# Inverting a gate on four partitions, ranks after the slots, diagonals ahead of the experts and a four-four split of the last sums, in a fused adaLN, attention and mixture-of-experts block

## The edit

- The gate gb is inverted once, as 4 x 256 values on four partitions, and TensorE spreads each row over 128 partitions through PSUM, two batches at a time; before, VectorE inverted it spread, 128 x 256 for each batch. The division of x by gb of batches 0 and 1, their shared activations and the first shared down product move ahead of the last batch's routing on each engine. TensorE adds x / gb in the shared down product, with the identity.
- The ranks leave the routing of each batch and are computed once, after the slots. A row carries its token's address only; the rank is counted where the rows are read, by an is_lt in place of an is_equal in the same operation.
- The diagonals are 16 in place of 20 and are made by ScalarE ahead of the experts, not in the last trip. Its exponential moves ahead of two of the shared sigmoids.
- At the end TensorE sums four tiles and VectorE four, GpSimd multiplies VectorE's four by the gate, and VectorE the others. The filling matmuls (SPIN) are 8 in place of 4 and stand behind the identity products.
- The planes are laid out by partition, so that each partition's 8 rows of a plane are 8 KB in one piece, where they were four pieces of 2 KB. The last plane is still read in four parts.

Declarations, the path for tokens beyond an expert's capacity and unchanged lines are left out.

```diff
-SCALED = (0, 3, 6)
-SUMMED = (1, 2, 4, 5, 7)
+SCALED = (0, 2, 4, 6)
+SUMMED = (1, 3, 5, 7)
 DIAGS = len(SUMMED) * TOPK
-SPIN = 4
-COMBINED = (0, 1, 3, 2, 4, 6, 5, 7)
+SPIN = 8
+TAIL_UNIT = float(B * T)
...
         over = sb("over", [P, NT, TOPK])
         slot_i = sb("slot_i", [P, TILES, TOPK], I32)
-        inverse_gate = sb("inverse_gate", [P, B, D])
...
-            contrib_rows = contrib_dram.rearrange("(k b p n) d -> k b p n d", k=TOPK, b=B, n=NT)
-            planes = contrib_dram.rearrange("(k b p n) d -> k p b n d", k=TOPK, b=B, n=NT)
+            contrib_rows = contrib_dram.rearrange("(k p b n) d -> k b p n d", k=TOPK, b=B, n=NT)
+            planes = contrib_dram.rearrange("(k p n) d -> k p n d", k=TOPK, p=P)
             def load_plane(k):
                 if k < TOPK - 1:
-                    sp.dma_start(contrib[:, k, :, :].rearrange("p (b n) d -> p b n d", n=NT), planes[k]).then_inc(plane_loaded[k], 16)
+                    sp.dma_start(contrib[:, k, :, :], planes[k]).then_inc(plane_loaded[k], 16)
                 else:
...
                 sp.wait_ge(returned[(last_user + k) % XRING], 16 * NH * ((last_user + k) // XRING + 1))
                 load_plane(k)
             out_tiles = out.rearrange("b (n p) d -> (b n) p d", p=P)
-            for i, n in enumerate(COMBINED):
-                sp.wait_ge(out_ready, i + 1)
-                sp.dma_start(out_tiles[n], res[:, n, :]).then_inc(stored, 16)
+            for b in range(B):
+                sp.wait_ge(sum_gated, b + 1)
+                sp.dma_start(out_tiles[SUMMED[b]], res[:, SUMMED[b], :]).then_inc(stored, 16)
+                sp.wait_ge(acc_gated, b + 1)
+                sp.dma_start(out_tiles[SCALED[b]], res[:, SCALED[b], :]).then_inc(stored, 16)
             sp.wait_ge(stored, 16 * TILES)
...
+            def spread_inverse(first):
+                pe.wait_ge(gate_inverted, 1)
+                pe.wait_ge(relu_done, B)
+                if first:
+                    pe.wait_ge(base_gated, first)
+                else:
+                    pe.wait_ge(consts, 8)
+                for i in range(2):
+                    pe.matmul(two(b_sim)[:, i, :], batch_row[:, first + i, :], inverse_gate[:, :],
+                              start=True, stop=True).then_inc(inverse_spread, 1)
...
                     pe.wait_ge(gated_done, B)
                 if b >= 2:
                     pe.wait_ge(base_ready, b - 1)
-                for n in range(NT):
-                    mm = pe.matmul(o[:, n, :], sh_act[:, b % 2, n * P:(n + 1) * P], shd[:, :], start=True, stop=True)
+                pe.wait_ge(base_gated, b + 1)
+                for n in range(NT):
+                    pe.matmul(o[:, n, :], sh_act[:, b % 2, n * P:(n + 1) * P], shd[:, :], start=True, stop=False)
+                    mm = pe.matmul(o[:, n, :], ident[:, :], res[:, NT * b + n, :], start=False, stop=True)
                 mm.then_inc(sh_down_mm, 1)
...
             logits_of(2)
             pe.wait_ge(sh_loaded, 48)
             shared_up(0)
+            spread_inverse(0)
             prefix(2)
             earlier_of(2)
             shared_up(1)
             tp_xn(3)
             logits_of(3)
+            spread_inverse(2)
+            shared_down(0)
             prefix(3)
             earlier_of(3)
             pe.wait_ge(earlier_ready, B)
             pe.matmul(counts_out, ones[:, :], earlier[:, B % 2, :], start=True, stop=True).then_inc(counts_mm, 1)
-            shared_down(0)
             shared_down(1)
             shared_up(2)
...
             down(E - 1, UNROLL - 1, n_ahead[-1 - AHEAD])
+            pe.wait_ge(eo_ready, E)
+            for i, n in enumerate(SUMMED):
+                pe.matmul((b_q, b_k, b_v, b_o)[i][:, 0:D], ident[:, :], res[:, n, :], start=True, stop=False)
             for i in range(SPIN):
                 pe.matmul(b_sim[:, 0:D], ident[:, :], rows[:, 0, 0:D], start=True, stop=True)
             pe.wait_ge(diag_ready, DIAGS)
-            pe.wait_ge(eo_ready, E)
...
-                    mm = pe.matmul((b_q, b_k, b_v, b_o, b_in)[i][:, 0:D], diag[i][:, k, :], contrib[:, k, n, :],
+                    mm = pe.matmul((b_q, b_k, b_v, b_o)[i][:, 0:D], diag[i][:, k, :], contrib[:, k, n, :],
                                    start=False, stop=(k == TOPK - 1))
...
-            def tails(b):
-                js = slice(NT * b, NT * b + NT)
-                dve.tensor_tensor(below[:, :, :, :], choice[:, js, None, :].to_broadcast([P, NT, TOPK, TOPK]),
-                                  choice[:, js, :, None].to_broadcast([P, NT, TOPK, TOPK]), ALU.is_lt).then_inc(below_done, 1)
-                dve.wait_ge(below_done, b + 1)
-                dve.tensor_reduce(rank[:, js, :], below[:, :, :, :], AX.X, ALU.add).then_inc(rank_done, 1)
-                dve.wait_ge(rank_done, b + 1)
-                if b == 0:
-                    dve.wait_ge(consts, 6)
-                dve.scalar_tensor_tensor(out=rows[:, js, D + TOPK:ROW], in0=rank[:, js, :], scalar=float(B * T),
-                                         in1=address_far[:, js, None].to_broadcast([P, NT, TOPK]),
-                                         op0=ALU.mult, op1=ALU.add).then_inc(tail_ready, 1)
+            def ranks():
+                dve.tensor_tensor(below[:, :, :, :], choice[:, :, None, :].to_broadcast([P, TILES, TOPK, TOPK]),
+                                  choice[:, :, :, None].to_broadcast([P, TILES, TOPK, TOPK]), ALU.is_lt).then_inc(below_done, 1)
+                dve.wait_ge(below_done, 1)
+                dve.tensor_reduce(rank[:, :, :], below[:, :, :, :], AX.X, ALU.add).then_inc(rank_done, 1)
+                dve.wait_ge(rank_done, 1)
+                dve.tensor_tensor(ranked[:, :, :, :], rank[:, :, None, :].to_broadcast([P, TILES, TOPK, TOPK]),
+                                  expert[:, None, 0:TOPK, None].to_broadcast([P, TILES, TOPK, TOPK]), ALU.is_equal).then_inc(rank_eq, 1)
...
                 dve.wait_ge(sh_down_mm, b + 1)
                 dve.wait_ge(ssq_done, NT * b + NT)
-                dve.tensor_tensor(h_tok[:, js, :], h_tok[:, js, :], two((b_v, b_o)[b % 2]), ALU.add).then_inc(base_ready, 1)
-            def gate_base(b):
+                dve.tensor_tensor(res[:, js, :], h_tok[:, js, :], two((b_v, b_o)[b % 2]), ALU.add).then_inc(base_ready, 1)
+            def ungate(b):
                 js = slice(NT * b, NT * b + NT)
-                dve.reciprocal(inverse_gate[:, b, :], modB[:, b, 3, :]).then_inc(gate_inverted, 1)
-                dve.wait_ge(gate_inverted, b + 1)
-                dve.wait_ge(base_ready, b + 1)
-                dve.tensor_tensor(res[:, js, :], res[:, js, :], inverse_gate[:, b, None, :].to_broadcast([P, NT, D]),
+                dve.wait_ge(inverse_spread, b + 1)
+                dve.wait_ge(centred_done, NT * b + NT)
+                dve.tensor_tensor(res[:, js, :], res[:, js, :], two(b_sim)[:, b % 2, None, :].to_broadcast([P, NT, D]),
                                   ALU.mult).then_inc(base_gated, 1)
-                dve.wait_ge(base_gated, b + 1)
-                dve.tensor_tensor(res[:, js, :], res[:, js, :], h_tok[:, js, :], ALU.add).then_inc(base_done, 1)
...
             centre(2)
             route(1)
             ffn_input(2)
-            tails(1)
             place(1)
             relu(3)
             rms_norm(2)
+            dve.wait_ge(mod_step, 5)
+            dve.reciprocal(inverse_gate[:, :], mod[:, 5, :]).then_inc(gate_inverted, 1)
             gate_attention(3)
             add_attention(3)
             route(2)
             centre(3)
-            tails(2)
             place(2)
             ffn_input(3)
             rms_norm(3)
+            ungate(0)
+            ungate(1)
+            shared_act(0)
+            shared_act(1)
             route(3)
-            tails(3)
             place(3)
...
             dve.tensor_reduce(count_max[:, :], counts_out, AX.X, ALU.max).then_inc(count_ready, 1)
             dve.tensor_tensor(margin[:, :, :], top[:, :, 0:TOPK], top[:, :, 0:1].to_broadcast([P, TILES, TOPK]),
                               ALU.subtract).then_inc(margin_done, 1)
-            shared_act(0)
-            shared_act(1)
+            ranks()
             shared_add(0)
-            shared_add(1)
-            gate_base(0)
-            shared_act(2)
-            gate_base(1)
-            shared_act(3)
-            shared_add(2)
-            gate_base(2)
-            shared_add(3)
-            gate_base(3)
             dve.wait_ge(exp_done, 1)
             dve.tensor_reduce(wsum[:, :], wts_scored[:, :, :], AX.X, ALU.add).then_inc(wsum_done, 1)
-            dve.tensor_tensor(ranked[:, :, :, :], rank[:, :, None, :].to_broadcast([P, TILES, TOPK, TOPK]),
-                              expert[:, None, 0:TOPK, None].to_broadcast([P, TILES, TOPK, TOPK]), ALU.is_equal).then_inc(rank_eq, 1)
+            ungate(2)
             dve.wait_ge(wsum_done, 1)
             dve.reciprocal(wsum[:, :], wsum[:, :]).then_inc(wrec_done, 1)
             dve.wait_ge(wrec_done, 1)
```

(101 more changed lines are left out.)

## The program it belongs to

```python
x = x + ga * attention(layernorm(x) * (1 + ca) + sa)
h = layernorm(x) * (1 + cb) + sb
n = rmsnorm(h) * norm_w
scores = softmax(n @ gate_w.T)                     # 1024 tokens x 32 experts
topk_w, topk_ids = top_k(scores, 4); topk_w /= sum(topk_w)
eo = (silu(buf @ w13_gate) * (buf @ w13_up)) @ w2  # buf: at most 256 tokens of each expert
routed = sum over the 4 choices of topk_w * eo
shared = (silu(n @ sh_gate) * (n @ sh_up)) @ sh_down
out = x + gb * (h + routed + shared)
```

## Baseline

| | us |
|---|---|
| median of 3 runs | 184.98 |
| lowest and highest | 184.74, 187.01 |
| time of the profiled execution | 185.68 |
| its span | 183.9 |
| PE busy in the span | 150.1 (82%) |
| DVE | 119.4 (65%) |
| POOL | 82.6 (45%) |
| ACT | 67.2 (37%) |

### One profiled run, no edit

How to read it: one execution, slowest core, us unless ns; L and a number is a source line. 1 busy time by engine, 2 the same in 40 slices (tenths; PEclk the granted TensorE clock), 3 DMA queues, 4 the chain that set the end, 5 groups by cost and what they waited for, 6 DMA issues and landing times.

```text
span 183.9 us, 3450 instructions
## 1 busy us (share of the span) xinstructions
PE 150.1 (82%) x876; PEld 124.6 (68%) x876; DVE 119.4 (65%) x387; ACT 67.2 (37%) x155; POOL 82.6 (45%) x99
## 2 busy tenths in 40 slices
PE   7999887977758642994399998999999989974990
PEld 5456765865657541862389977999999879763880
DVE  6246688297986828399966545676686776712364
ACT  4234327135351151040064533444455487800000
POOL 7000000006877877774003765777777784660000
PEclk9999999999999985597569999999999999996699
DMA  5999589999999989982728995645644541169925
GB/s 181 375 361 424 224 366 416 416 400 373 388 386 388 362 270 334 391 302 88 233 82 226 337 367 171 191 138 148 189 142 143 175 147 50 59 151 393 392 106 198
DMA packets 32428, 48.21 MB, mean 262 GB/s; under 512 B 3935, under 2 KB 26245, under 8 KB 31376
## 3 DMA queue, kind: packets, MB, share of 16 engines
q1 hardware_dynamic: 28048, 37.72, 59.9%
q0 software_dynamic: 3792, 8.53, 12.4%
q10 hardware_dynamic: 560, 1.59, 2.3%
HBM read 29.59 MB, written 20.20 MB: 271 GB/s over the span
## 4 chain that ended last, share of the span: by engine, by line
PE 45%; DMA 17%; DVE 13%; issue 11%; POOL 7%; ACT 3%; POOLq 2%; SPq 1%; ACTq 0%; DVEq 0%
PE bank L671 18%; PE bank L682 10%; POOL slots L1288 7%; PE bank L656 6%; PE bank L737 5%; DMA sb_modB<-mod_rows 5%; DMA sb_weights<-in_L_wmod_dram 3%; DMA sb_weights<-contrib 3%; PE bank L531 2%; DMA mod_rows<-sb_mod 2%; DMA slots<-sb_rows,sb_slot_i 2%; DMA sb_xin<-slots 1%; DMA contrib<-sb_eo,sb_back_i 1%; SPq L311 1%; DVE sb_bn L747 1%
## 5 line engine op out<-in xcount | busy, mean ns | idle before, releaser
L1373 POOL DMA_INDIRECT contrib<-sb_eo,sb_back_i x47 | 46.0, 979 | 33.1 <-DVE sb_back_i L1023 19.2
L1288 POOL DMA_INDIRECT slots<-sb_rows,sb_slot_i x32 | 33.3, 1039 | 47.8 <-DVE sb_slot_i L865 38.1
L671 PE MATMUL bank<-sb_xT,sb_weights 128*128 128x128 f32 (+3 forms) x256 | 39.8, 299 | 1.8 <-DVE sb_act L1028 0.9
L671 PEld LDWEIGHTS bank<-sb_xT,sb_weights 128*128 128x128 f32 x256 | 35.1, 195 | 3.3 <-issue 2.9
L1220 ACT ACTIVATE sb_xT<-bank 128x512 f32<-128x512 f32 x32 | 19.1, 597 | 25.0 <-PE bank L656 24.9
L682 PE MATMUL bank<-sb_weights,sb_act 128*128 128x256 f32 x94 | 26.0, 384 | 0.5 <-DVE sb_act L1028 0.3
L1028 DVE TENSOR_TENSOR sb_act<-sb_g_act,bank 128x256 f32<-128x256 f32 x32 | 13.5, 421 | 15.9 <-ACT sb_g_act L1225 14.1
L1033 DVE COPY sb_eo<-bank 128x512 f32<-128x512 f32 x32 | 21.8, 681 | 0.0
L656 PE MATMUL bank<-sb_ident,sb_xin 128*128 128x128 f32 x94 | 16.4, 287 | 3.3 <-DMA sb_xin<-slots 3.3
L656 PEld LDWEIGHTS bank<-sb_ident,sb_xin 128*128 128x128 f32 x94 | 13.1, 150 | 7.0 <-issue 4.0
L1225 ACT ACTIVATE sb_g_act<-bank 128x256 f32<-128x256 f32 x32 | 12.2, 381 | 14.2 <-PE bank L671 14.2
(11 more groups left out here) (152 smaller groups left out, 232.7 us busy)
## 6 DMA issues: line engine op xcount, KB each, us to landing
slots<-sb_xin SPq DMA_DIRECT2D x8, 1056.0 KB, 11.7
sb_weights<-in_L_ffn_w_dram SPq DMA_DIRECT2D x32, 256.0 KB, 4.8
sb_xin<-slots SPq DMA_DIRECT2D x16, 264.0 KB, 3.0
sb_weights<-in_L_ffn_w_dram SPq DMA_DIRECT2D x32, 128.0 KB, 6.7
sb_weights<-contrib SPq DMA_DIRECT2D x3, 1024.0 KB, 6.2
sb_xin<-slots SPq DMA_DIRECT2D x16, 132.0 KB, 2.8
sb_modB<-mod_rows SPq DMA_DIRECT2D x4, 512.0 KB, 13.2
sb_res<-in_L_attn_x_dram SPq DMA_DIRECT2D x4, 256.0 KB, 8.7
```

The source lines that it names most:

```text
L671: mm = pe.matmul(two((b_q, b_k)[u % 2])[:, i, 0:width], w13_sb[:, e, k, i * I:(i + 1) * I], xT[:, u % 2, k, 0:width], start=(k == 0), stop ...
L1288: pool.indirect_dma_start(slots_dram, bass.IndirectOffsetOnAxis(ap=slot_i[:, j, k:k + 1], axis=0), rows[:, j, :], None, bounds_check=E * C ...
L1373: pool.indirect_dma_start(contrib_dram, bass.IndirectOffsetOnAxis(ap=back_i[:, r, h:h + 1], axis=0), eo[:, r, h, :], None, bounds_check=la ...
```

## Measured

The kernel now needs 1.9% more time.

| | before | after |
|---|---|---|
| median, us | 184.86 | 188.67 |
| lowest and highest | 184.62, 187.01 | 187.6, 190.02 |
| ratio to before, 95% interval | | 1.0187 [1.0102, 1.0273] |
| time of the profiled execution | 185.68 | 187.6 |
| its span | 183.9 | 185.8 |

The kernel became slower by some 1.9%, and yet its last store lands 2.4 us earlier. (The 1.9% is the ratio of all runs, with its interval; the medians differ by 2.1%.) What stands between is in the program's last instructions. First the kernel before: every instruction at the line that closes the program, with its count, its duration in ns (least, median, most), and its first and last start.

What follows compares the result with a forecast made beforehand. It took GpSimd's dispatch to bound the path before the experts, and planes from DRAM, TensorE's sums and gated stores after them. Terms +0.9 - 0.5 - 1.6 = -1.2 us gave 183.8 us, range 181.6 to 185.8.

Steps and rivals of the forecast that it cites:

- the tail: After the last plane arrives: TensorE does 16 products, not 20, and VectorE's additions and gates set the end, 1.1 us earlier.
- The rival: Strongest way to no gain: late fourth batch costs 2 us or more, GpSimd's multiplications slow VectorE in the tail; 185.8 us.
- The late fourth batch: Routing before dispatch: products ahead of the last prefix make slots ready near 75.6, GpSimd 1.5 us late; taken as +0.9 us.
- the case of a full clock: Routing of the fourth batch: with TensorE at full clock, the passes ahead of the last prefix cause no delay.
- the reciprocals: VectorE, 78 to 91 us: the 7 us left out lie beside the dispatch and its transfers, and bring nothing.
- The three tail operations: First batch, in front of its slots: their removal saves 0.5 us, so dispatch may begin 0.5 us earlier.
- The reciprocal on four partitions: VectorE's routing stretch: it fits the 1.7 us in which VectorE waits.
- The last trip: Last trip of the experts: ScalarE loses 20 diagonals and a few gaps of TensorE close, -0.5 us.
- the 1.6 us: Tail's total forecast gain: the end 1.1 us earlier, and some 0.5 us from longer packets.
- the 0.5 us for longer packets: Tail, plane reads from DRAM: longer packets give some 0.5 us.
- TensorE would be warm: Tail: twice the spin just ahead of the planes should keep TensorE warm, where its clock was 0.50.

## Afterwards

### Why the prediction was wrong

The prediction was a gain of 1.2 us (183.8 us, 181.6 to 185.8). The changed kernel took 188.67 us, 3.8 us more than before.

**The main cause: GpSimd got the last work of the kernel, and its program closes with a drain of 7 us.** The four accumulated tiles are multiplied by the gate on GpSimd, the last at 178.3 us. The closing drain starts with it and ends at 185.6 us, 4.5 us after all stores had landed (181.1). In the kernel before the same drain took 6.6 us from 167.6, when GpSimd had nothing left to do, and was hidden behind the plane reads. With these multiplications moved to VectorE and nothing else changed, the kernel took 185.02 us, 3.7 us less. The kernel before with a mere wait for the last gated tile added on GpSimd took 190.03 us, 4.4 us more than its 185.59 us beside it. So the cost belongs to the end of GpSimd's program, and both directions show it. (The 3.7 us compare two series of runs; against the kernel before that ran beside each, it is 4.4 us.) The drain itself hardly changed: its 7.3 us are the 6.6 us of before and the 0.7 us of the last multiplication, beside which it began.

The Trainium skill (VectorE: DVE Perf Modes, "The DRAIN you can't avoid") puts the DRAINs of the runtime's preamble and postamble at about 12 ns, on all engines. The ones here bear the line that closes the kernel's own program. SyncE's took 13 ns, but GpSimd's took 6.5 to 7.3 us, VectorE's 0.7 to 2.0 us, TensorE's 1.0 to 2.8 us and ScalarE's 0.4 to 1.3 us, so that figure can't be carried over to them.

**The step that failed is the tail**: "VectorE (16 additions at 0.42, 4 gates) then sets the end, 1.1 us earlier". The work did end earlier, the last store by 2.4 us, but what set the end was GpSimd's drain, for which the sum had no term, though the trace of the kernel before had it with 6.6 us. The rival named GpSimd's multiplications as a load on VectorE. They are, but it is small: they took 0.72 us each, and two of VectorE's additions beside them took 0.83 us in place of 0.47, 0.7 us in all. The Trainium skill (SBUF — State Buffer, "Who interferes with whom") says that a VectorE operation with two inputs in SBUF and a GpSimd operation that reads SBUF hold the shared port pair one at a time. By that rule these additions wait for GpSimd's; the trace agrees with its 0.83 us.

**The late fourth batch was foreseen, its price only in part.** Predicted: two spread products and the first shared down product ahead of the last prefix, at half clock, make the slots ready near 75.6 and GpSimd start near 76.6; the profile shows 75.96 and 76.75. That this came so near is in part luck. The forecast let the batch come 1.5 us earlier by the operations left out of the routing, but its transposes began only 0.4 us earlier (65.80, before 66.19); in exchange its logits still had the full clock and took 1.08 us, where they had taken 1.62. The term was set at +0.9 us, as a mean with the case of a full clock. Against the kernel before, VectorE's product of the first expert came 0.6 us later (96.26, before 95.62), and in an execution with the gates on VectorE, where the clock had fallen some 2 us earlier, 2.3 us later (97.91). Against the same program with these products behind the prefix, the price is larger: on top of the gates on VectorE, that took the kernel from 185.02 to 181.79 us, 3.2 us. The fourth batch then began at 74.54, where it had begun at 78.51. The clock was at half from 69 us on in all five profiles, so the full clock deserved next to no weight.

**A step that failed and helped: the reciprocals.** The forecast said that the 7 us of reciprocals left out lie beside the dispatch and bring nothing. In the kernel before they stood ahead of VectorE's last sum of the shared expert, and TensorE starts the experts only behind that sum: 1.1 us behind it, at 90.39, while the first expert's rows had landed at 89.59. Without them TensorE starts 0.33 us after the rows land, so by these two profiles they cost 0.5 us before. In the other profile with the reciprocals in place (the kernel before with the wait added) the sum came 1.5 us later and the start with it, at 91.97, although the reads of the rows had been issued no later. Together with a landing of the last scatter that took 0.3 us less (2.46 us, before 2.77), this is why that scatter was issued 1.5 us later after the change (85.70, before 84.18) and the first expert's product came only 0.6 us later. The price of the reciprocals is read from these traces; no run took them out alone.

**The other terms.** The three tail operations gone from the first batch shortened VectorE's way from its norm to its slots by the 0.5 us forecast (from 39.33 to 41.53 before, from 39.23 to 40.90 after). GpSimd's first scatter began at 42.5 before and 42.1 after; but it also began at 42.1 in the other profile of the old routing and at 42.4 in the other two of the new one, so an earlier dispatch is not shown. The reciprocal on four partitions found room: the third and fourth batches were not late for it. The last trip (experts 23 to 31), without its 20 diagonals on ScalarE, took 14.5 us in all three profiles, against 14.8 and 15.0 us with them: 0.3 to 0.6 us, near the 0.5 us forecast. The tail from the last expert's product to the last landed store shrank from 24.1 to 22.3 us, near the 1.6 us, but not in the parts forecast. From the first additions on the third plane to the last store, where 1.1 us was forecast, it gained 0.7 us (9.0 to 8.3), and 0.4 to 0.5 us with the gates on VectorE. From the issue of the first plane's read to those additions, where no row priced the 0.5 us for longer packets, it gained 0.7 us (12.4 to 11.7), and 0.4 to 0.9 us over all five profiles. Reads with longer packets may be the reason, but no run changed them alone. That TensorE would be warm was right: its clock from 168 to 172 us rose from 0.50 to 1.00.

In the two profiles the parts add up to the 1.9 us between the spans (183.9 and 185.8): the first expert's product 0.6 us later, the experts 1.3 us shorter, the tail up to the last store 1.8 us shorter, and behind the last store 4.7 us in place of 0.4.

Put together, the changed kernel carries two costs, taken out one after the other: 3.7 us for GpSimd's late end, and then 3.2 us for the products ahead of the last prefix. Without both it is 3.8 us faster than the kernel before on the same chip (181.79 to 185.59 us, ratio 0.9803 [0.9745, 0.9861]). How that rest divides among reciprocals, diagonals, packets, tile split and filling matmuls was not tried by runs of their own.

### What to carry to other kernels

Before giving an engine work near the end, look up how long its closing instructions take in the trace of the kernel as it is, and when they ran; 6.6 us of drain that no busy share counts stood there, and in this kernel work or a wait on GpSimd that ends less than 6.6 us before the last store has landed moves the end of the program. Where a step waits for two things that come within a microsecond of each other, look at both: here the profile named the rows, and VectorE's sum came last. An operation put ahead of a step that feeds a saturated engine is priced at the clock that its stretch has, and at the run in which that clock falls earliest. When a change moves the last landed store and the span in opposite directions, read what follows the store.

### What the runs showed of the hardware

- GpSimd's closing drain took 6.5 to 6.6 us in four profiles, and 7.3 us where it began beside a multiplication of 0.7 us, whether it began 4 us or 18 us after its last scatter had been issued, so it is not a wait for that scatter. What it does in that time is left open.
- TensorE's clock fell at different moments in two executions with the same instructions up to there: its mean from 66 to 69 us was 0.91 in one and 0.54 in the other, each after 2.7 us in which TensorE was idle, up to 65.8 and 66.1 us.
- A VectorE addition of 128 x 256 with a GpSimd multiplication beside it took 0.83 us in place of 0.47.
